# Key tiles of eight steep heads attend only to queries within reach, in narrower steps

### What is the reference?

```python
q, k, v = qkv[0], qkv[1], qkv[2]                 # 16 heads of 8 features
q = q * cos + _rotate_half(q) * sin              # k likewise
attn = jnp.einsum('bhqd,bhkd->bhqk', q, k) * SCALE
diff = pos[None, :] - pos[:, None]               # key - query
diff = jnp.where(diff > 0, 0.0, diff)            # keys ahead of the query: no penalty
attn = attn + (diff[None] * slopes[:, None, None] * MAX_BIAS)[None]   # MAX_BIAS = 8
w = jax.nn.softmax(attn, axis=-1)
out = jnp.einsum('bhqk,bhkd->bhqd', w, v)
...
x = x + 0.5 * _L0_ffn_ref(_layernorm(x), ...)
x = x + _L0_attn_ref(_layernorm(x), ...)
x = x + 0.5 * _L0_ffn_ref(_layernorm(x), ...)
```

### What does the change do?

For heads 0 to 3 and 4 to 7 a key tile serves only the queries up to `REACH` (80 and 304) positions behind its end. With `queries_of` a tile of group 0 in the second half of a sequence has 0, 0, 0, 80, 208, 336, 464, 512 queries, and of group 1 has 0, 48, 176, 304, 432, 512, 512, 512; in the first half they have 208, 336, 464, 512 ... and 432, 512 .... A tile without queries has no step; of 256 steps 240 are left, and 48 of them are narrower than 512. Scores, exponential and weighing of a step take its width. On the chip each head's bound is held against its own limit, from slope and reach. The list of tokens is made anew.

```diff
+REACH = (80, 304)
+UNDERFLOW = 106.0
...
+    reach = np.array([REACH[h // GH] + 1 if h // GH < len(REACH) else 0 for h in range(HEADS)], np.float32)
+    c["reach"] = np.stack([reach * 4.0, np.where(reach > 0, -UNDERFLOW / 2, 2 * SHIFT_LIMIT)], 1).astype(np.float32)
...
+                (slope_head[:, :], io["L0_attn_slopes"].rearrange("(h a) -> h a", a=1)),
+                (reach[:, :], consts["reach"]),
...
+                v.tensor_scalar(allowed[:, :], slope_head[:, :], reach[:, 0:1], reach[:, 1:2], ALU.mult, ALU.add).then_inc(prep_v, 1)
+                dve.wait_ge(prep_v, 5)
+                v.tensor_scalar(allowed[:, :], allowed[:, :], SHIFT_LIMIT, None, ALU.min).then_inc(allowed_set, 1)
...
+def queries_of(half, g, kt):
+
+    if g >= len(REACH):
+        return CHUNK
+    return min(CHUNK, (kt + 1) * P + REACH[g] - CHUNK * half)
+
+
+def steps_of(half, g):
+
+    bins = []
+    for kt in sorted(range(KT), key=lambda kt: (-queries_of(half, g, kt), kt)):
+        cols = queries_of(half, g, kt)
+        if cols <= 0:
+            continue
+        bins.append([(kt, cols, 0)])
+    return sorted(bins, key=lambda b: b[0][0])
...
--    ("C", 3, dict(front=(388, 391, 392), norm=(394, 397, 402, 404), route=(405, 406, 407, 409, 410), coef=411,
-        hidden=(406, 407, 410, 411, 414, 415, 416, 417), ...
-    ("C", 6, dict(front=(446, 449, 450), norm=(452, 455, 456, 458), route=(459, 460, 461, 462, 463), coef=464,
-        hidden=(460, 461, 464, 465, 468, 469, 470, 471), spread=(468, 469, 470, 471), outs=(462, 462, 463, 463, 466, 466,
-        467, 467, 470, 471, 472, 472, 473, 473, 474, 474), residual=475)),
-    ("C", 7, dict(front=(471, 473, 475), last=(473, 473, 472, 474, 474, 475, 477), norm=(482, 483, 484, 486), ...
++    ("C", 3, dict(front=(373, 378, 387), norm=(389, 392, 393, 395), route=(396, 397, 398, 399, 400), coef=401,
+        hidden=(396, 397, 398, 399, 400, 401, 402, 403), ...
+    ("C", 6, dict(front=(435, 441, 445), norm=(447, 450, 451, 453), route=(454, 455, 456, 457, 458), coef=459,
+        hidden=(454, 455, 456, 457, 458, 459, 460, 461), spread=(461, 462, 463, 464), outs=(456, 456, 457, 457, 458,
+        458, 459, 459, 464, 464, 465, 465, 466, 466, 467, 467), residual=468)),
+    ("C", 7, dict(front=(465, 467, 469), last=(467, 467, 466, 468, 468, 469, 471), norm=(476, 477, 478, 480), ...
...
             def score(n):
-                limit = min(max((kt + 1) * P - CHUNK * half, 0), CHUNK)
-                for lo, hi, ahead in pieces(limit, CHUNK):
-                    for j in range(GH):
-                        ...
-                        last = nc.tensor.matmul(scores[:, j, lo:hi], k_full[rows, g, kt * P:(kt + 1) * P], ...
+                for kt, cols, at in held:
+                    limit = min(max((kt + 1) * P - CHUNK * half, 0), cols)
+                    for lo, hi, ahead in pieces(limit, cols):
+                        for j in range(GH):
+                            ...
+                            last = nc.tensor.matmul(scores[:, j, at + lo:at + hi], k_full[rows, g, kt * P:(kt + 1) * P], ...
...
             def weigh(n):
-                    last = nc.tensor.matmul(acc[BLOCK * j:BLOCK * j + VW, :], v_res[:, c // HALVES, kt, col:col + VW],
-                                            weights[:, n % WEIGHTS, j, :], start=(kt == 0), stop=(kt == KT - 1))
+                        last = nc.tensor.matmul(acc[BLOCK * j:BLOCK * j + VW, 0:cols], v_res[:, c // HALVES, kt, col:col + VW],
+                                                weights[:, n % WEIGHTS, j, at:at + cols], ...
...
             def weight(n):
+                cols = slice(0, width_of(n))
-                nc.scalar.activation(weights[:, n % WEIGHTS, :, :], scores[:, :, :], ACT.Exp).then_inc(exps_done, 1)
+                nc.scalar.activation(weights[:, n % WEIGHTS, :, cols], scores[:, :, cols], ACT.Exp).then_inc(exps_done, 1)
...
-                v.tensor_scalar(within[:, b:b + 1], bound[:, b:b + 1], SHIFT_LIMIT, None,
-                                ALU.is_le).then_inc(bound_step, 1)
+                v.tensor_tensor(within[:, b:b + 1], bound[:, b:b + 1], allowed[:, :], ALU.is_le).then_inc(bound_step, 1)
```

More of the change, by code:

```diff
@@ L443, in moments, with quad_of, width_of, on_diagonal @@
                            in1=var_in[:, which, :], op0=ALU.mult, op1=ALU.add).then_inc(step, 1)
+def queries_of(half, g, kt):
[10 more added lines that the diff above has]
+    return sorted(bins, key=lambda b: b[0][0])
+STEP_LIST = [(group, i, pieces) for group in range(GROUPS_ALL)
+             for i, pieces in enumerate(steps_of(group // HG % HALVES, group % HG))]
+QUADS = len(STEP_LIST)
+START = [sum(1 for of, _, _ in STEP_LIST if of < group) for group in range(GROUPS_ALL + 1)]
+CHUNK_START = [START[HG * c] for c in range(CHUNKS + 1)]
+def quad_of(n):
+    group, i, pieces = STEP_LIST[n]
+    c, g = divmod(group, HG)
+    return group, c, g, pieces
+def width_of(n):
+    return sum(cols for _, cols, _ in STEP_LIST[n][2])
+def on_diagonal(c, kt):
+    return kt // TILES == c % HALVES
+def diagonals_of(n):
+    group, c, g, pieces = quad_of(n)
+    return [at + P * (kt % TILES) for kt, _, at in pieces if on_diagonal(c, kt)]
+DIAGONALS_THROUGH = [0]
+for _n in range(QUADS):
+    DIAGONALS_THROUGH.append(DIAGONALS_THROUGH[-1] + len(diagonals_of(_n)))
 class Job:
@@ L475, in __init__ @@
             if self.batch >= 1:
-                at["fill"] = max(at["fill"], HEAD_STEPS + HALVES * HG * KT * (self.batch - 1) + 6)
+                at["fill"] = max(at["fill"], HEAD_STEPS + CHUNK_START[HALVES * (self.batch - 1)] + 6)
         self.ends = (kind, chunk) == ("C", CHUNKS - 1)
@@ L508 @@
         statistics=1, moments=14, power=19, take_xt=34, take_low=37, bound=209, minus=211, fill=219))),
[L509 to L549, removed]
@@ L556 @@
[L556 to L559, removed]
+    ("A", 2, dict(front=(0, 0, 0), norm=(100, 118, 122, 216), route=(218, 219, 220, 221, 222), coef=223,
+        hidden=(217, 218, 219, 220, 221, 222, 223, 224), spread=(225, 226, 227, 228), outs=(219, 220, 221, 222, 224,
+        225, 225, 226, 228, 228, 229, 229, 230, 230, 231, 231), residual=232, norm2=(233, 235, 236), qk=(238, 239, 240,
+        241), value=(242, 242), norms=(244, 245), own=dict(xload=76, moments=106, power=111, take_xt=168,
+        take_low=200))),
@@ new lines @@
+    ("A", 3, dict(front=(0, 0, 0), norm=(216, 221, 226, 232), route=(236, 237, 238, 240, 244), coef=245,
+        hidden=(233, 234, 235, 236, 237, 243, 246, 247), spread=(247, 248, 249, 250), outs=(238, 239, 240, 241, 243,
+        244, 244, 245, 250, 250, 251, 251, 252, 252, 253, 253), residual=254, norm2=(255, 257, 258), qk=(260, 261, 262,
+        263), value=(264, 264), norms=(266, 267), own=dict(xload=130))),
+    ("A", 4, dict(front=(0, 0, 0), norm=(238, 245, 248, 253), route=(254, 255, 256, 258, 261), coef=262,
+        hidden=(254, 255, 256, 257, 258, 259, 265, 268), spread=(265, 266, 267, 268), outs=(260, 261, 263, 266, 267,
+        269, 269, 270, 270, 271, 271, 272, 272, 273, 273, 274), residual=275, norm2=(276, 278, 279), qk=(281, 282, 283,
+        284), value=(285, 285), norms=(287, 288))),
@@ new lines @@
+    ("A", 5, dict(front=(0, 0, 0), norm=(259, 262, 274, 276), route=(279, 280, 281, 283, 284), coef=286,
+        hidden=(276, 277, 278, 279, 280, 286, 289, 290), spread=(288, 289, 290, 291), outs=(281, 282, 283, 284, 287,
+        287, 288, 291, 291, 292, 292, 293, 293, 294, 294, 295), residual=296, norm2=(297, 299, 300), qk=(302, 303, 304,
+        305), value=(306, 306), norms=(308, 309))),
+    ("C", 0, dict(front=(255, 264, 275), norm=(281, 290, 295, 297), route=(298, 299, 300, 301, 302), coef=303,
+        hidden=(298, 299, 300, 301, 307, 310, 311, 312), spread=(307, 310, 311, 312), outs=(302, 304, 305, 308, 308,
+        308, 308, 309, 310, 311, 313, 313, 314, 314, 315, 315), residual=316)),
@@ new lines @@
+    ("A", 6, dict(front=(0, 0, 0), norm=(291, 300, 313, 316), route=(317, 318, 319, 320, 321), coef=322,
+        hidden=(315, 317, 318, 319, 320, 321, 322, 323), spread=(324, 325, 326, 327), outs=(317, 318, 319, 320, 321,
+        323, 324, 324, 327, 327, 328, 328, 329, 329, 330, 330), residual=331, norm2=(332, 334, 335), qk=(337, 338, 339,
+        340), value=(341, 341), norms=(343, 344))),
+    ("A", 7, dict(front=(0, 0, 0), norm=(305, 314, 325, 331), route=(332, 335, 336, 337, 341), coef=342,
+        hidden=(332, 333, 334, 335, 336, 342, 345, 346), spread=(344, 345, 346, 347), outs=(337, 337, 338, 339, 340,
+        343, 343, 344, 347, 347, 348, 348, 349, 349, 350, 350), residual=351, norm2=(352, 354, 355), qk=(357, 358, 359,
+        360), value=(361, 361), norms=(363, 364))),
@@ new lines @@
+    ("C", 1, dict(front=(283, 293, 296), norm=(315, 329, 351, 353), route=(355, 356, 357, 358, 359), coef=360,
+        hidden=(354, 355, 356, 362, 365, 366, 367, 368), spread=(365, 366, 367, 368), outs=(357, 358, 359, 362, 363,
```

(107 more changed lines are left out.)

34 lines of the change are left out of this document (11 added, 23 removed).

### What does the profiler show before the change?

One profiled execution on the slowest core, in us unless ns is written; L12 is line 12 of the kernel. 1 busy time (PEld: TensorE's weight loads), 2 busy tenths in 40 slices (PEclk: granted clock), 3 DMA queues, 4 the chain that ended last, 5 costly groups with the idle time before them and its releaser, 6 DMA issues.

```text
span 786.6 us, 14489 instructions
## 1 busy us (share of the span) xinstructions
PE 740.7 (94%) x5542; PEld 372.4 (47%) x5542; DVE 434.7 (55%) x1162; ACT 611.9 (78%) x497; POOL 204.4 (26%) x174
## 2 busy tenths in 40 slices
PE   5996999999999999999999999999999999999967
PEld 4884443444444444344443443444444454444446
DVE  4677525747756746646357537455464454545344
ACT  3684788878788878878889788688888888888814
POOL 1015221332233322432223322322213113231310
PEclk9998799999999999999999999999999999999989
DMA  7014412022153221033112200223130200200100
GB/s 250 1 37 145 116 47 63 15 87 72 44 141 96 53 81 31 5 106 94 38 41 63 85 5 18 86 61 87 45 100 8 58 2 5 61 5 18 41 14 18
DMA packets 40942, 46.09 MB, mean 59 GB/s; under 512 B 9122, under 2 KB 27146, under 8 KB 40738
## 3 DMA queue, kind: packets, MB, share of 16 engines
q1 hardware_dynamic: 39058, 43.70, 20.3%
q10 hardware_dynamic: 1808, 1.39, 0.6%
HBM read 25.48 MB, written 19.32 MB: 57 GB/s over the span
## 4 chain that ended last, share of the span: by engine, by line
PE 74%; ACT 16%; issue 3%; DVE 2%; DMA 1%; POOL 1%; SPq 0%; POOLq 0%; DVEq 0%
PE f_acc L979 24%; PE f_scores L960 15%; PE f_bank_o L1102 15%; ACT weights L1334 15%; PE f_bank_h L935 10%; PE f_bank_c L1080 2%; PE f_acc L1102 1%; PE f_bank_h L1137 1%; PE f_scores L935 1%; PE f_bank_h L1004 1%; PE f_bank_c L1045 1%; PE f_bank_c L1056 1%; PE f_bank_c L1047 1%; ACT weights L1328 1%; PE f_bank_h L1035 1%
## 5 line engine op out<-in xcount | busy, mean ns | idle before, releaser
L1334 ACT ACTIVATE weights<-f_scores 128x2048 f32<-128x2048 f32 x248 | 465.8, 1878 | 101.5 <-PE f_scores L960 95.9
L979 PE MATMUL f_acc<-weights,v_res 128*9 128x512 f32 x2048 | 268.7, 597 | 0.6 <-DVE weights L1722 0.6
L1102 PEld LDWEIGHTS f_bank_o<-w_out,f_hid 128*128 128x128 f32 x928 | 115.8, 192 | 97.1 <-issue 89.4
L960 PE MATMUL f_scores<-q_op,k_full 25*128 25x512 f32 (+7 forms) x1408 | 132.7, 412 | 17.7 <-ACT weights L1334 8.5
L1102 PE MATMUL f_bank_o<-w_out,f_hid 128*128 128x128 f32 x928 | 137.7, 289 | 0.0
L1722 DVE TENSOR_TENSOR weights<-weights,ediag 128x512 f32<-128x512 f32 x128 | 92.0, 719 | 71.8 <-ACT weights L1334 64.3
L1371 POOL TENSOR_TENSOR f_hid<-f_hid,f_relu 128x512 f32<-128x512 f32 x52 | 76.2, 1466 | 163.2 <-DVE f_hid L1587 163.2
L1371 POOL TENSOR_TENSOR f_hid<-f_relu 128x512 f32<-128x512 f32 x52 | 58.4, 1125 | 203.1 <-ACT f_relu L1248 203.1
L960 PEld LDWEIGHTS f_scores<-q_op,k_full 25*128 25x128 f32 (+1 forms) x1408 | 60.9, 185 | 84.9 <-ACT weights L1334 57.4
L1587 DVE TENSOR_TENSOR f_hid<-f_relu,f_bank_c 128x512 f32<-128x512 f32 x54 | 37.0, 685 | 95.1 <-ACT f_relu L1248 64.8
L935 PE MATMUL f_bank_h<-xn_t,w_hi 128*128 128x512 f32 x224 | 84.5, 459 | 1.4 <-DVE xn_t L1487 1.4
(11 more groups left out here) (241 smaller groups left out, 721.5 us busy)
## 6 DMA issues: line engine op xcount, KB each, us to landing
q_parts<-f_parts SPq DMA_DIRECT2D x24, 256.0 KB, 3.0
k_parts<-f_parts SPq DMA_DIRECT2D x24, 256.0 KB, 3.1
q_op<-q_parts SPq DMA_DIRECT2D x48, 96.0 KB
k_full<-k_parts SPq DMA_DIRECT2D x48, 96.0 KB
o_scratch<-f_o_out SPq DMA_DIRECT2D x124, 18.0 KB
x_ln<-in_L_attn_x_dram SPq DMA_DIRECT2D x8, 256.0 KB, 3.3
rope<-const_rope SPq DMA_DIRECT2D x1, 2048.0 KB, 10.2
x_scratch<-f_res SPq DMA_DIRECT2D x8, 256.0 KB, 2.4
```

The lines of the kernel that those rows point to most:

```text
L960: last = nc.tensor.matmul(scores[:, j, lo:hi], k_full[rows, g, kt * P:(kt + 1) * P], q_op[rows, g, CHUNK * half + lo:CHUNK * half + hi], s ...
L979: last = nc.tensor.matmul(acc[BLOCK * j:BLOCK * j + VW, :], v_res[:, c // HALVES, kt, col:col + VW], weights[:, n % WEIGHTS, j, :], start= ...
L1102: last = nc.tensor.matmul(made[:, t * P:(t + 1) * P], hid[:, m, t * P:(t + 1) * P], w_out[:, m, :], start=(m == 0 and t == (2 * side if jo ...
L1334: nc.scalar.activation(weights[:, n % WEIGHTS, :, :], scores[:, :, :], ACT.Exp).then_inc(exps_done, 1)
```

### What were the times without the change?

| | us |
|---|---|
| time, median of three (789.48 to 791.05) | 789.6 |
| span of the profiled execution, first to last instruction | 786.6 |
| TensorE (PE) busy, 5,542 matmuls | 740.7 (94%) |
| ScalarE (ACT) busy | 611.9 (78%) |
| VectorE (DVE) busy | 434.7 (55%) |
| weighing, 2,048 matmuls into f_acc: busy | 268.7 |
| scores, 1,408 matmuls into f_scores: busy | 132.7 |
| exponential of 128 x 2048, 248 of them: mean of one | 1.878 |
| idle time of ScalarE just before these, mostly until the scores | 101.5 |
| first scores of the attention, last exponential start at | 77.2, 744.5 |

### What did the forecast say?

The prediction took TensorE to bound the kernel, with exponential plus scores close behind. 51 us off TensorE, less 12.5 for the new list and loads, gave about 39 us gained: 751 us, 8 in 10 between 733 and 770.

### Did it help?

Run time went down by 3.4%.

| | before | after |
|---|---|---|
| time, median (range of the runs), us | 790.3 (789.5 to 792.0) | 764.7 (758.4 to 771.8) |
| ratio, 95% interval | | 0.966 (0.960 to 0.972) |
| span of the profiled execution, us | 786.6 | 756.6 |
| first exponential starts at, us | 78.1 | 76.8 |
| from there to the start of the last exponential ("attention"), us | 666.3 | 622.0 |

The profiled execution after is the fastest of four (758.4 us). One of the four, 771.8 us, counts as a slow run; the other three have a median of 761.0 us. The attention is 44.3 us shorter and the tail 15.7 us longer.

The account below looks back on a forecast made before the run.

Parts of the forecast that it names:

- TensorE bounds the kernel, the exponential is the second limit: Attention: TensorE, busy 98.7 of 100 us, sets the end; exponential plus scores, some 2.4 us against 2.6 a step, is close behind.
- 51 us come off TensorE: Attention steps: 23 us from dropped steps, 20 from narrower weighings and 8 from narrower scores leave TensorE, 51 us in all.
- 16 dropped steps are worth 23 us, the narrowing 28: Attention: 16 dropped steps at 1.42 us take 23 us off TensorE; 48 narrower ones save 20 in weighing, 8 in scores.
- The last-but-one feed-forward behind the attention is work moved, not added: After the last attention step: 11 us of feed-forward moved there, not added, but with fewer neighbours to fill its waits.
- Steps without feed-forward work are set by exponential plus scores, about 1 us above 1.42 us; 12 us come off for this and the moved chunk: Steps 388 to 395 and 427 to 434: full steps wait about 1 us beyond TensorE's 1.42; 12 us lost including moved feed-forward.
- Half a microsecond for two more loads at the start: Kernel start: two more loads cost half a microsecond of the gain.
- The way to the other side: 45 or more of 240 steps lacking feed-forward and the moved chunk's waits showing: near 795 us; chance of slower 0.05.

### Why the range held and the centre was 14 us low

The main cause of the 25.6 us gained (790.3 to 764.7, ratio 0.966): the 48 narrower steps. With the dropping kept but all 240 steps at full width the kernel took 788.9 us, so the narrowing bought 24.2 us and the dropping, together with its new list, 1.4, which is within the noise. The narrowing pays through two engines at once: with the exponential alone narrower the kernel took 774.0 us, with scores and weighing alone narrower 781.6 us. The dropping's worth went to the new list: under the old list it was 15.9 us, and the narrowing's 13.7.

Below, the attention is the stretch from the first exponential to the last, and the tail what stands behind it. Point by point, of a prediction of 751 us in 733 to 770:

- **"TensorE bounds the kernel, the exponential is the second limit."** This step failed. The two are equally close. The prediction put the round of an exponential and the next scores at 2.4 us, under a step's 2.6; it is 1.88 + 0.61 = 2.49 us, and before the change some 110 of 255 steps took under 2.52 us, the mean being 2.61. TensorE was 98% busy in the attention (651.3 of 666.4 us), which fits a feed-forward that fills the time this round leaves free. Relieving TensorE alone gave 7.3 us, ScalarE alone 14.9, both 24.2. The kernel with TensorE alone relieved lost part of its gain to the granted clock, 0.941 to 0.960 over its runs against 0.976 to 0.980 of the other; without that the two halves are nearly equal, by an estimate from the traces 8 to 10 us each.
- **"51 us come off TensorE."** Too large: from the first exponential on, its busy time fell by 41.0 us (681.0 to 640.0). The term was 10 us too large, of the 14 us by which the centre missed. The weighing gave 30.2 instead of 36 us and the scores 11.3 instead of 15. A narrower matmul is not shorter in proportion: weighings of 464 columns took 605 ns on average, those of 512 took 603, those of 48 still 208. Under the old list TensorE's busy time was 660.4 us with the 16 steps emptied and 640.9 with the 48 narrowed as well: the narrowing was worth 19.5 us of it where the prediction had 28, the dropping 20.6 where it had 23.
- **"16 dropped steps are worth 23 us, the narrowing 28."** The old list with only 16 steps emptied took 773.4 us against 789.2, 15.9 us for the dropping. The new list took that back.
- **"The last-but-one feed-forward behind the attention is work moved, not added."** This step failed too. Inside the attention a hidden tile (three matmuls of the feed-forward) is free where the round sets the step: a step with one took 2.49 us, as did one without. With the 16 steps dropped and all others at full width, the new list made the attention only 3.0 us shorter than the old one (647.8 against 650.8 us; some 6 to 7 us at equal clock) and the tail 17.1 us longer (59.4 against 42.3). With narrower steps, where TensorE has less time to spare, the trade is nearly even: attention 11.4 us shorter, tail 13.1 us longer.
- **"Steps without feed-forward work are set by exponential plus scores, about 1 us above 1.42 us; 12 us come off for this and the moved chunk."** The mechanism of these steps was right (2.49 us, of which TensorE worked 1.49), and its idle time did grow by 12.4 us. That the size fits is in part luck: behind such steps the clock halved, and half clock shows as busy time what was idle before (a step of 2.78 us with the same 16 matmuls and 0.16 us of idle time).
- **What the prediction lacked: the clock.** The idle steps can let TensorE's granted clock fall from full (2.4 GHz) to half (1.2 GHz): after two idle times of 1.0 us each, a step's eight weighings took 1.90 us instead of 1.05 and the step 2.78 instead of 2.49. The Trainium skill, "TensorE: Matmul & The Clock Gate", section "What's actually happening", says that a gate passes only part of the clock's pulses, depending on how busy TensorE has lately been; the traces agree, with most falls right behind steps with idle time, though the same idle steps kept full clock in other executions. With useless matmuls put into ten idle steps the kernel took 757.2 us instead of 764.7, at a granted clock of 0.982 in four of five runs instead of 0.947 to 0.972. The intervals of the two ratios overlap (0.957 to 0.962 and 0.960 to 0.972), so the gain is likely and its size open. The spread of 758 to 772 us goes with the clock: the two runs at 0.947 and 0.949 took 771.8 and 768.5 us, the two at 0.965 and 0.972 took 758.4 and 761.0.
- **"Half a microsecond for two more loads at the start."** Not to be seen: the first exponential starts at 78.1 us before and at 76.8 after, and in the kernels derived from the change anywhere from 76.9 to 79.5.
- **The way to the other side** was that steps without feed-forward and the moved chunk eat the gain. They ate the dropping's part of it, and the narrowing was left.

So the range, 37 us wide, held by its width and not by its working: the limit that it named was one of two, and the list that it charged with 12 us took nearly all that the dropping was worth.

Still open is how much of the remaining loss is the new list and how much the clock: the old list with the narrower steps took 759.7 us, the new one with ten idle steps filled 757.2 us, and no run had both faults mended.

### What carries over to other kernels?

Where one engine is 98% busy, look whether its filling work merely occupies time that another round of waits sets: here every step before the change took at least 2.48 us, and work that rode in it for nothing made the tail 17 us longer and the loop only 3 us shorter (some 6 to 7 at equal clock) when it was moved out. Taking work off such a balanced loop pays in full only when both limits fall together, and it stays below the share of columns: a weighing of 48 columns took 208 ns, one of 512 took 603. After thinning out TensorE's work, read the granted clock again, in every run, since idle stretches that cost nothing by themselves can halve it for the work that follows; a comparison of two kernels then holds the clock's part as well as the change's.

### What did the runs show of the hardware?

- Two successive idle times of 1.0 us, in steps of 2.5 us, were followed by half clock in the change (granted clock 0.50). The same steps kept full clock for three such idle times in the kernel with full width and for four in the one with only the exponential narrower, so the same steps do not always bring the fall.
- At half clock eight weighings took 1.90 us instead of 1.05, four scores matmuls 0.80 instead of 0.51. A step with 1.0 us of idle time grew from 2.49 to 2.78 us, one that TensorE fills from 2.49 to 4.37.
- More work went with a faster kernel: with 30 matmuls without use the median was 757.2 us instead of 764.7 (761.0 without its slowest run), at a granted clock of 0.982 in four of five runs; the fifth, at 0.964, took 763.1 us.
- ScalarE's exponential follows its columns well: 1,878 ns for 2,048 and 864 ns for 832, so 0.834 ns a column over the difference. The Trainium skill, "ScalarE: Activation LUTs", section "Step-by-step: what each stage is for", gives 0.833 ns an element; the trace agrees.
